# A fused graph convolution and mixture of experts: the Theta product as 32-row tiles

## The chip, the core and the metric

One NeuronCore of a Trainium2 chip. The metric is the device time of one launch in microseconds, median of the runs. TensorE, VectorE, ScalarE, GpSimd and the SP queue run in parallel, each in its own program order, and wait for each other by semaphores only.

## What is computed

The input `x` is 16 batches of 256 channels ("nodes" here) by 16 x 16. A layer norm over the channels comes first, then an attention-weighted graph convolution per batch, with a residual; then every one of the 4096 tokens goes to two of eight experts. The convolution is what the change touches:

```python
prod2 = jnp.einsum('bnt,btm->bnm', lhs2, rhs2)
S = jnp.einsum('kj,bij->bik', V_s, jax.nn.sigmoid(prod2 + b_s))
S = _col_softmax(S)
for k in range(cheb.shape[0]):
    r = jnp.einsum('mn,bmn,bmft->bnft', cheb[k], S, x)
    out = out + jnp.einsum('bnft,fo->bnot', r, Theta[k])
sg = jax.nn.relu(out)
tc = conv_general_dilated(sg.transpose(0, 2, 1, 3), tw, ...)
y = jax.nn.relu(res + tc)                       # res: 1x1 convolution of x
x = x + ((y - mu) / jnp.sqrt(var + 1e-05) * gamma + beta)
```

The kernel multiplies by Theta ahead of the sum over nodes: `z = x Theta[k]` per node, then the sum over nodes with `cheb[k] * S`.

## The kernel before

All data of the convolution is float32 and stays in SBUF; a batch lies as two halves of 128 partitions (8 values of t times 16 features) by 256 nodes. The batches go through a software pipeline: `step(f, q)` is run on every engine for f = -1 to 17, and each engine's `step` is a list written by hand. In step f four batches are worked on at once: `a = f + 1` (its attention logits: L460, L479), `f` (softmax, Theta product, graph convolution: L415, L403, L434, L496), `k = f - 1` (time convolution `y`, layer norm, residual: L424 to L426, L443, L489, L509) and `d = f - 2` (token norm and routing: L452, L469, L520). Beside this, each step loads four 128x512 pieces of expert weights and splits them in a high and a low bfloat16 half: the SP queue loads (L300), ScalarE rounds (`split_hi`, L616), VectorE subtracts (`split_lo`, L930), and the next load of the same buffer waits for the subtraction (`s_wlo`). The steps are unrolled by two inside a loop of the engines.

On TensorE a step's order is: L415 logits of the softmax, one Theta matmul, L424 to L426 `y`, one Theta matmul, L434 transposes of the probabilities, L443 mean, L452 token transposes, L460 attention rows, L469 router, two Theta matmuls (L403), L479 attention product, L489 variance, L496 graph convolution (eleven of twelve), L509 transposes of the row rstd, L520 ranks, the twelfth of L496.

A Theta matmul (`z_part`) takes 128 rows of `xn`, as weights, and the block-diagonal `thB`, 128 x 384: block t holds the 3 x 16 columns of Theta for that t's 16 rows, all else in it is zero. ScalarE copies each result from PSUM (`z_copy`, L620). VectorE's step begins with the end of the batch before (L911, L913, L915), then L938 softmax maximum, L955 scaling of the probabilities, L962 token norm, L970 centring, L975 the three products with `cheb`, L985 the bias of the attention, and from L873 to L877 a reciprocal square root by Newton steps with the router's top two between its links. GpSimd has the power for the token norm (L1165), a copy of the attention operands (L1145) and four scatters of token rows to DRAM (L1157).

Of the kernel before, what the change touches and what calls it, by code (L numbers as in the profile page):

```python
# [33 lines left out]
P = 128  # L34
B = 16
# [17 lines left out]
POOL_SET = 11  # L53
# [23 lines left out]
def metaformer_kernel(nc, xin, pack, wall, ebc, out):  # L77
    with ExitStack() as ctx:
# [40 lines left out]
        qqs = [carve(96).rearrange("p (h m t) -> p h m t", h=2, m=3) for _ in range(2)]  # L119
# [234 lines left out]
        def _(pe):  # L354
# [44 lines left out]
            def z_part(f, q, nt, h):  # L399

                if nt == 1:
                    pe.wait_ge(s_zc, 4 * f + h + 1)
                pe.matmul(bank[2 + h][:, 0:KC * P], xn[q][:, h, nt * P:(nt + 1) * P], thB,  # L403
                          start=True, stop=True).then_inc(s_z, 1)

            def step(f, q):
                a, f, k, d = batches(f)
                p = 1 - q
                if f is not None:
# [27 lines left out]
                if k is not None:  # L437

                    pe.wait_ge(s_yc, k + 1)
                    if not first(k):  # L440
                        pe.wait_ge(s_x1, k)
                    for h in range(2):
                        last = pe.matmul(bank[6][:, 0:N], const("avg"), y[:, h, :], start=(h == 0), stop=(h == 1))  # L443
                    last.then_inc(s_mean, 1)
# [10 lines left out]
                if a is not None:  # L455

                    pe.wait_ge(s_xn, a + 1)
                    pe.wait_ge(s_qs, a + 1)
                    for h in range(2):
                        last = pe.matmul(bank[5][0:3 * T, 0:N], qqs[p][:, h].rearrange("p m t -> p (m t)"), xn[p][:, h, :],  # L460
                                         start=(h == 0), stop=(h == 1))
                    last.then_inc(s_lr, 1)
# [9 lines left out]
                if f is not None:  # L472
                    z_part(f, q, 1, 0)
                    z_part(f, q, 1, 1)
                if a is not None:

                    pe.wait_ge(s_lrc, a + 1)
# [3 lines left out]
                    last.then_inc(s_pr, 1)  # L481
# [10 lines left out]

                def gconv(h, parts):
# [93 lines left out]
        def _(act):  # L587
# [30 lines left out]
            def z_copy(f, nt, h):  # L618
                act.wait_ge(s_z, 4 * f + 2 * nt + h + 1)
                act.activation(z[:, nt, h].rearrange("p k c -> p (k c)"), bank[2 + h][:, 0:KC * P], ACT.Copy).then_inc(s_zc, 1)  # L620

            def step(f, q):
# [5 lines left out]
                if f is not None:  # L628
# [5 lines left out]
                    z_copy(f, 0, 0)  # L634
                if k is not None:
                    act.wait_ge(s_y, k + 1)
                    act.activation(y.rearrange("p h n -> p (h n)"), bank[5][:], ACT.Relu, bias=biasT).then_inc(s_yc, 1)
                if f is not None:
                    z_copy(f, 0, 1)
                if a is not None:  # L640
                    normalise(xn[p], a).then_inc(s_xn, 1)
# [3 lines left out]
                if a is not None:  # L645
                    act.wait_ge(s_lr, a + 1)
                    act.activation(lr[0:T, 0, :], bank[5][0:T, 0:N], ACT.Copy)
                    act.activation(lr[0:T, 1, :], bank[5][2 * T:3 * T, 0:N], ACT.Copy).then_inc(s_lrc, 1)
# [5 lines left out]
                if f is not None:  # L654
                    z_copy(f, 1, 0)
                    z_copy(f, 1, 1)
# [50 lines left out]
        def _(dve):  # L707
# [215 lines left out]
            wlo_f = wlo_x[:, 0:E * WCH * 512]  # L923
            whi_f = whi[:].rearrange("p e c -> p (e c)")

            def split_lo(f, j):

                dve.wait_ge(s_whi, 4 * f + j + 1)
                at = bass.ds((4 * f + j) * 512, 512)
                tt(wlo_f[:, at], stage[j], whi_f[:, at], ALU.subtract).then_inc(s_wlo, 1)  # L930

            def step(f, q):
# [24 lines left out]
                if d is not None:  # L957
# [6 lines left out]
                    last.then_inc(s_tn, 1)  # L964
                if k is not None:
                    if not first(k, 3):
                        dve.wait_ge(s_x1s, 16 * (k - 2))
                    split_lo(k, 0)
                    dve.wait_ge(s_mean, k + 1)
                    tt(cen, y, bank[6][:, 0:N].unsqueeze(1).broadcast_to([P, 2, N]), ALU.subtract).then_inc(s_cen, 1)  # L970
                if f is not None:
                    dve.wait_ge(s_st, f + 1)
                    ch = const("cheb").rearrange("p (k c) -> p k c", k=KC)
                    for kc in range(KC):
                        last = tt(am[:, kc].rearrange("p m n -> p (m n)"), bank[0][:], ch[:, kc, :], ALU.mult)  # L975
                    last.then_inc(s_a, 1)
# [3 lines left out]
                if k is not None:  # L980
                    for j in range(1, 4):
                        split_lo(k, j)
# [266 lines left out]
```

## Time and profile before

| what | us |
|---|---|
| median of 3 runs (834.04 to 835.14) | 834.83 |
| the profiled execution, its own time | 837.63 |
| its span in the profile | 835.7 |
| TensorE, streams busy | 736.1 (88%) |
| TensorE, weight loads | 612.5 (73%) |
| VectorE | 592.4 (71%) |
| ScalarE | 424.4 (51%) |
| GpSimd | 240.5 (29%) |

The span goes from the first instruction to the last; the execution's own time has some 2 us more around it. The convolution's loop runs to about 358 us, the experts from about 400 us on. A float32 matmul stands in the trace as two instructions of stream and two of weight load, so counts there are twice those of the code. Busy time of TensorE is a bad measure of how well it is used, since streams overlap; starts are the better one.

### The profile page before, as it was taken

What the parts mean: (1) busy time and instruction counts of PE and PEld (TensorE: products, weight loads), DVE (VectorE), ACT (ScalarE), POOL (GpSimd) and SP (SyncE); (2) the same over time, 40 slices, a digit from 0 to 9 for tenths busy, and PEclk for the clock granted to TensorE, in tenths of its full rate; (3) what the DMA queues carried; (4) which work ended last, traced back from release to release, by engine and by line L of the source; (5) the groups of instructions that cost most, each with busy time, mean ns of one, the idle gap of its engine ahead of it and who ended that gap; (6) DMA issues with size and microseconds to landing.
All of it is one profiled execution on the core that took longest, in us unless ns stands there. A gap on an engine that the chain in (4) does not pass through costs nothing.

```text
span 835.7 us, 19527 instructions
## 1 busy us (share of the span) xinstructions
PE 736.1 (88%) x5289; PEld 612.5 (73%) x5290; DVE 592.4 (71%) x1925; ACT 424.4 (51%) x1063; POOL 240.5 (29%) x234
## 2 busy tenths in 40 slices
PE   1759999999999999931989999999999999998772
PEld 1646777777777777721779899998998899986562
DVE  6943788878888888864367777777777777776453
ACT  2415555555565556411645556666555555564450
POOL 4300022222233222233023333333333333333222
PEclk9879999999999999975899999999999999999887
DMA  9000233322323342215724565555454555446441
GB/s 329 22 27 1 75 93 113 99 88 88 101 91 108 105 121 93 89 55 176 96 41 76 83 89 88 88 79 87 82 86 84 85 85 84 78 88 88 66 65 20
DMA packets 59447, 73.40 MB, mean 88 GB/s; under 512 B 4945, under 2 KB 48977, under 8 KB 59281
## 3 DMA queue, kind: packets, MB, share of 16 engines
q1 hardware_dynamic: 44928, 53.77, 28.0%
q0 software_dynamic: 13392, 18.10, 12.3%
q10 hardware_dynamic: 1088, 1.07, 0.4%
q8 instruction: 19, 0.31, 0.1%
q14 instruction: 20, 0.16, 0.1%
HBM read 48.24 MB, written 24.68 MB: 87 GB/s over the span
## 4 chain that ended last, share of the span: by engine, by line
PE 46%; issue 31%; POOL 8%; DVE 7%; DMA 5%; DVEq 1%; POOLq 1%; ACT 0%; SPq 0%; ACTq 0%
PE bank L562 21%; PE bank L579 21%; POOL xbuf L1157 7%; PE bank L535 2%; DMA o<-work 2%; DVE work L754 2%; DMA o<-wlo_x,work 1%; DMA wlo_x<-xin 1%; DVE work L730 1%; DMA work<-xbuf 1%; POOL work L1192 0%; POOL work L1145 0%; PE bank L415 0%; DVE work L1109 0%; PE bank L460 0%
## 5 line engine op out<-in xcount | busy, mean ns | idle before, releaser
L698 ACT ACTIVATE work<-bank,cst 128x256 bf16<-128x256 f32 (+1 forms) x312 | 156.3, 501 | 173.7 <-PE bank L562 173.7
L579 PE MATMUL bank<-whi,work 128*128 x1136 | 194.6, 278 | 6.7 <-issue 4.9
L562 PE MATMUL bank<-wlo_x,whi 128*128 128x256 bf16 (+1 forms) x1248 | 195.3, 266 | 0.1
L562 PE MATMUL bank<-wlo_x 128*128 128x256 bf16 (+1 forms) x624 | 162.2, 266 | 0.0
L579 PE MATMUL bank<-wlo_x,work 128*128 x568 | 157.6, 277 | 0.0
L699 ACT ACTIVATE bank<-bank,cst 128x256 f32<-128x256 f32 (+1 forms) x312 | 149.9, 480 | 0.0
L1085 DVE TENSOR_TENSOR work<-bank,work 128x512 bf16<-128x512 f32 (+1 forms) x156 | 96.3, 639 | 55.2 <-ACT bank L699 55.0
L579 PEld LDWEIGHTS bank<-whi,work 128*128 128x128 bf16 x1136 | 112.3, 100 | 23.9 <-issue 9.5
L562 PEld LDWEIGHTS bank<-wlo_x,whi 128*128 x1248 | 117.6, 99 | 15.2 <-issue 0.4
L496 PE MATMUL bank<-work 128*128 128x256 f32 x384 | 90.5, 386 | 0.0
L1192 POOL TENSOR_TENSOR work<-work,mvh 128x2 f32<-128x2 f32 (+1 forms) x39 | 31.9, 817 | 195.8 <-DVE work L1103 172.8
L496 PEld LDWEIGHTS bank<-work 128*128 128x128 f32 x384 | 70.5, 190 | 8.6 <-issue 0.3
L1165 POOL TENSOR_TENSOR work<-work 128x2 f32<-128x2 f32 x16 | 12.8, 800 | 219.2 <-DVE work L921 219.2
L1196 POOL DMA_INDIRECT o<-wlo_x,work x36 | 56.6, 1573 | 52.3 <-DVE wlo_x L1114 44.1
L1157 POOL DMA_INDIRECT xbuf<-work x64 | 64.2, 1003 | 21.9 <-issue 17.3
L1196 POOL DMA_INDIRECT o<-work x35 | 55.0, 1572 | 49.5 <-DVE work L1114 44.6
L562 PEld LDWEIGHTS bank<-wlo_x 128*128 x624 | 61.7, 99 | 6.9
L579 PEld LDWEIGHTS bank<-wlo_x,work 128*128 128x128 bf16 x568 | 56.7, 100 | 7.5
L1097 DVE TENSOR_TENSOR work<-work,bank 128x256 f32<-128x256 f32 x71 | 29.9, 421 | 35.9 <-PE bank L579 30.9
L403 PE MATMUL bank<-work 128*128 128x384 f32 x128 | 50.3, 497 | 0.0
L535 PE MATMUL bank<-cst,work 128*128 128x128 f32 x144 | 24.1, 288 | 27.9 <-DMA work<-xbuf 26.4
L1109 DVE SCALAR_TENSOR_TENSOR work<-work 128x256 f32<-128x256 f32 x71 | 31.6, 481 | 14.1 <-POOL work L1192 14.1
(199 smaller groups left out, 1179.7 us busy)
## 6 DMA issues: line engine op xcount, KB each, us to landing
work<-ebc SPq DMA_DIRECT2D x39, 384.0 KB, 7.0
work<-wall SPq DMA_DIRECT2D x48, 256.0 KB, 3.1
work<-xbuf SPq DMA_DIRECT2D x35, 260.0 KB, 2.7
wlo_x<-xin SPq DMA_DIRECT2D x4, 1024.0 KB, 11.5
cst<-wall SPq DMA_DIRECT2D x16, 256.0 KB, 3.2
o<-wlo_x SPq DMA_DIRECT2D x16, 256.0 KB, 2.2
cst<-pack SPq DMA_DIRECT2D x1, 2033.0 KB, 13.3
xbuf<-pad ACTq DMA_DIRECT2D x4, 260.0 KB, 3.9
```

The costliest lines, as they stand in the source:

```text
L403: pe.matmul(bank[2 + h][:, 0:KC * P], xn[q][:, h, nt * P:(nt + 1) * P], thB, start=True, stop=True).then_inc(s_z, 1)
L496: last = pe.matmul(bank[4][:, h * N:(h + 1) * N], z[:, n % 2, h, n // 2, :], am[:, n // 2, n % 2, :], start=(n == 0), stop=(n == 2 * KC - 1))
L535: last = pe.transpose(bank[4][:, d * TILE + a * P:d * TILE + (a + 1) * P], xrow[q][:, a, d * P:(d + 1) * P], ident)
L562: last = pe.matmul(hp, wt[:, col:col + P], xt[q][:, d, 0:w], start=(n == 0), stop=(n == 5))
L579: last = pe.matmul(bank[6 + a][:, 0:N], ht[p][:, c, a * P:(a + 1) * P], wt[:, col:col + N], start=(n == 0), stop=(n == 3 * FC - 1))
L698: act.activation(hhi[q][:, c, 0:w], hp, ACT.Gelu, bias=b)
L699: last = act.activation(hp, hp, ACT.Gelu, bias=b)
L1085: tt(hlo[q][:, 2 * h:2 * h + 2, 0:ws], bank[h][:].rearrange("p (c k) -> p c k", c=2)[:, :, 0:ws], hhi[q][:, 2 * h:2 * h + 2, 0:ws], ALU.su ...
L1109: stt(r[:, a, :], r[:, a, :], mrs[:, a:a + 1], be, ALU.mult, ALU.add)
L1157: pool.indirect_dma_start(out=xbuf, out_offset=bass.IndirectOffsetOnAxis(idx[p][:, h, s:s + 1].bitcast(U32), 0), in_=rows[p][:, h, s, :], ...
L1192: pool.tensor_tensor(mrs[:, 0:w], mvv[:, 0:w], mvh[:, 0:w], ALU.pow).then_inc(s_mpw, 1)
L1196: pool.indirect_dma_start(out=out, out_offset=bass.IndirectOffsetOnAxis(xrow[o][:, a, N + 1:N + 2].bitcast(U32), 0), in_=yo[p][:, a, :], i ...
```

## The change

- The Theta product is cut into four row tiles of 32 rows (two values of t), each 128 nodes by 96 columns, in four PSUM banks (2 to 5): sixteen matmuls, all of them right behind `y`, in place of four at three places. The four copies on ScalarE go by tile and are spread over its step.
- The result of `y` goes to bank 6, which holds the mean and the transposed row rstd too; `y` therefore waits for `s_x1` of the batch before.
- The order of TensorE behind the probabilities' transposes is new: token transposes, mean, router, attention rows, variance, attention product, graph convolution.
- The attention rows are computed as 112 columns, so that the operands of the attention product lie at partitions 0 and 32, and its two halves go to two banks (1 and 5).
- The low halves of the expert weights are computed on GpSimd and no longer on VectorE; the copy of the attention operands comes after the matmul that reads them (one buffer in place of two). The bias of the attention is added in two halves between links of the Newton chain, and the products with `cheb` stand around the centring.

```diff
-            def z_part(f, q, nt, h):
-                if nt == 1:
-                    pe.wait_ge(s_zc, 4 * f + h + 1)
-                pe.matmul(bank[2 + h][:, 0:KC * P], xn[q][:, h, nt * P:(nt + 1) * P], thB,
-                          start=True, stop=True).then_inc(s_z, 1)
+            thq = thB.rearrange("p (k r c) -> p k r c", k=KC, r=4)
+
+            def theta(f, q):
+                for nt in range(2):
+                    for h in range(2):
+                        for r in range(4):
+                            at = slice(32 * r, 32 * r + 32)
+                            zp = bank[2 + r][:, (2 * nt + h) * KC * 32:(2 * nt + h + 1) * KC * 32]
+                            last = pe.matmul(zp.rearrange("p (k c) -> p k c", k=KC), xn[q][at, h, nt * P:(nt + 1) * P],
+                                             thq[at, :, r, :], start=True, stop=True)
+                            if nt == 1 and h == 1:
+                                last.then_inc(s_z, 1)
...
-                    z_part(f, q, 0, 0)
                 if k is not None:
                     pe.wait_ge(s_sg, k + 1)
+                    if not first(k):
+                        pe.wait_ge(s_x1, k)
                     for h in range(2):
-                        yp = bank[5][:, h * N:(h + 1) * N]
+                        yp = bank[6][:, h * N:(h + 1) * N]
...
                 if f is not None:
-                    z_part(f, q, 0, 1)
+                    theta(f, q)
...
-                    for jt in range(2):
-                        last = pe.matmul(bank[1][:, jt * N:(jt + 1) * N], lr[0:T, 1, jt * P:(jt + 1) * P], lr[0:T, 0, :],
-                                         start=True, stop=True)
+                    for h in range(2):
+                        last = pe.matmul(bank[5][0:7 * T, 0:N], qqs[:, h].rearrange("p m t -> p (m t)"), xn[p][:, h, :],
+                                         start=(h == 0), stop=(h == 1))
...
+                    for jt in range(2):
+                        at = slice(2 * T * jt, 2 * T * jt + T)
+                        last = pe.matmul(bank[1 if jt == 0 else 5][:, 0:N], lr[at, 1, jt * P:(jt + 1) * P], lr[at, 0, :],
+                                         start=True, stop=True)
...
-            def z_copy(f, nt, h):
-                act.wait_ge(s_z, 4 * f + 2 * nt + h + 1)
-                act.activation(z[:, nt, h].rearrange("p k c -> p (k c)"), bank[2 + h][:, 0:KC * P], ACT.Copy).then_inc(s_zc, 1)
+            def z_copy(f, r):
+                act.wait_ge(s_z, 4 * f + r + 1)
+                zr = z.rearrange("p n h k c -> p (n h k) c")[:, :, 32 * r:32 * r + 32]
+                act.activation(zr, bank[2 + r][:, 0:4 * KC * 32].rearrange("p (g c) -> p g c", c=32), ACT.Copy).then_inc(s_zc, 1)
...
             def step(f, q):
...
+                if k is not None:
+                    if not first(k, 3):
+                        pool.wait_ge(s_x1s, 16 * (k - 2))
+                    if d is not None:
+                        pool.wait_ge(s_tn, k)
+                    for j in range(4):
+                        split_lo(k, j)
                 if a is not None:
-                    if not first(a):
-                        pool.wait_ge(s_lr, a)
-                    stage_qq(a + 1, q)
+                    pool.wait_ge(s_lr, a + 1)
+                    stage_qq(a + 1)
```

Where instructions move, in the order as built. TensorE, one step of the loop, from `y` on (L424 to L426; behind the change L432 to L434), before:

```order
L403 MATMUL bank<-work 128x384
L434 MATMUL bank<-cst,work 128x128 x4
...
L443 MATMUL bank<-work,cst 128x256 x2
L452 MATMUL bank<-cst,work 128x128 x4
...
L460 MATMUL bank<-work 48x256 x2
L469 MATMUL bank<-cst,work 128x8 x4
...
L403 MATMUL bank<-work 128x384
...
L403 MATMUL bank<-work 128x384
L479 MATMUL bank<-work 128x256 x2
L489 MATMUL bank<-cst,work 128x16 x4
```

and with the change, with what each waits for (in the new numbers L408 is Theta, L443 the probabilities, L453 the tokens, L460 the mean, L468 the router, L478 and L497 the attention, L488 the variance):

```order
L432 MATMUL bank<-work 128x256 [waits x1]
...
L408 MATMUL bank<-work 128x96 x16
L443 MATMUL bank<-cst,work 128x128 [waits prob]
...
L453 MATMUL bank<-cst,work 128x128 [waits tok_norm,exp]
...
L460 MATMUL bank<-work,cst 128x256 [waits y]
...
L468 MATMUL bank<-cst,work 128x8 [waits tokT]
...
L478 MATMUL bank<-work 112x256 [waits z]
...
L488 MATMUL bank<-cst,work 128x16 [waits router_logits,square]
...
L497 MATMUL bank<-work 128x256 [waits lr]
```

The tile matmuls stand in one block ahead of the transposes, the mean has moved behind the token transposes, and the attention product behind the variance. GpSimd, one step of the loop, with the change (L1177 the subtractions, which stood on VectorE as L930; L1165 the two small copies; L1184 the scatters):

```order
L1192 TENSOR_TENSOR work<-work 128x2 [waits tok_var]
...
L1177 TENSOR_TENSOR wlo_x<-work,whi 128x512
...
L1177 TENSOR_TENSOR wlo_x<-work,whi 128x512
...
L1177 TENSOR_TENSOR wlo_x<-cst,whi 128x512
...
L1177 TENSOR_TENSOR wlo_x<-work,whi 128x512
...
L1165 COPY work<-work 128x2x2x16 x2
L1184 DMA xbuf<-work 35072x260 [waits route_rows,pool_constants]
```

Four subtractions now stand between the power and the scatters of the same step.

## Rows read from the trace of the kernel before

**Rows 1.** By stretch: length; busy us (count) of PE, PEld, DVE, ACT, POOL; PEclk; DMA.

```profile
94.18:336.32 242.14, 242.13 (x1197) 187.34 (x1196) 197.64 (x820) 137.53 (x299) 59.63 (x74) 1.00 0.32 97
206.00:224.61 18.61, 18.61 (x93) 14.44 (x92) 15.23 (x65) 10.56 (x23) 4.88 (x6) 1.00 0.35 99
```

**Rows 2.** Timeline of TensorE, one step: start, us to the last end, form, count.

```profile
206.00 1.89 PE L415 MATMUL bank<-work,cst 128*128 128x256 f32 x8
207.73 0.81 PE L403 MATMUL bank<-work 128*128 128x384 f32 x2
208.37 0.59 PE L424 MATMUL bank<-work 128*128 128x256 f32 x2
...
210.96 0.81 PE L403 MATMUL bank<-work 128*128 128x384 f32 x2
211.75 0.66 PE L434 MATMUL bank<-cst,work 128*128 128x128 f32 x4
...
213.65 1.06 PE L460 MATMUL bank<-work 128*48 128x256 f32 x4
214.64 1.06 PE L469 MATMUL bank<-cst,work 128*128 128x8 f32 x8
215.56 1.54 PE L403 MATMUL bank<-work 128*128 128x384 f32 x4
217.02 1.13 PE L479 MATMUL bank<-work 16*128 16x256 f32 x4
218.08 1.07 PE L489 MATMUL bank<-cst,work 128*128 128x16 f32 x8
218.99 5.00 PE L496 MATMUL bank<-work 128*128 128x256 f32 x22
223.83 0.38 PE L509 MATMUL bank<-cst,work 128*128 128x128 f32 x2
```

**Rows 3.** Timeline of VectorE, the same step; in brackets the idle time before and its releaser.

```profile
205.63 0.87 DVE L911 SCALAR_TENSOR_TENSOR work<-work,cst,bank 128x256 f32<-128x256 f32 x2 [0.55 <-PE bank L509]
...
206.88 0.87 DVE L913 SCALAR_TENSOR_TENSOR wlo_x<-work,cst,wlo_x 128x256 f32 x2
...
208.83 0.67 DVE L938 TENSOR_REDUCE work<-bank 128x2 f32<-128x512 f32 x1
...
211.61 0.74 DVE L962 TENSOR_SCALAR work<-wlo_x,work 128x256 f32 x2
...
219.18 0.19 DVE L873 TENSOR_SCALAR work<-bank 128x32 f32<-128x32 f32 x1 [0.30 <-PE bank L489]
...
223.30 0.29 DVE L877 COPY work<-work 128x256 f32<-128x256 f32 x1
```

**Rows 4.** Timeline of ScalarE, the same step.

```profile
212.19 1.08 ACT L594 ACTIVATE work<-wlo_x,work 128x256 f32 x2
213.75 0.60 ACT L644 ACTIVATE work<-bank 128x512 f32<-128x512 f32 x1 [0.48 <-PE bank L452]
...
215.80 0.63 ACT L653 ACTIVATE work<-work 128x512 f32<-128x512 f32 x1 [0.29 <-PE bank L469]
```

**Rows 5.** GpSimd, groups of instructions by line: busy us, mean ns, idle before.

```profile
L1140 POOL TENSOR_SCALAR work<-wlo_x,work 128x256 f32<-128x256 f32 x8 | 11.6, 1452 | 17.6 <-DVE work L747 17.6
...
L1145 POOL COPY work<-work 128x64 f32 x12 | 3.1, 257 | 0.0
```

**Rows 6.** DMA issues of the page: KB each, us to landing.

```profile
work<-wall SPq DMA_DIRECT2D x48, 256.0 KB, 3.1
```

**Rows 7.** Weight loads by line, 90 to 360 us: busy us, mean ns, idle before.

```profile
L489 PEld LDWEIGHTS bank<-cst,work 128*128 128x128 f32 x112 | 13.6, 191 | 4.6 <-issue 4.3
...
L479 PEld LDWEIGHTS bank<-work 16*128 16x128 f32 x52 | 8.6, 184 | 7.9 <-issue 7.1
```

**Rows 8.** By stretch as in rows 1, before the loop runs full.

```profile
57.00:60.40 3.40, 1.43 (x6) 0.66 (x4) 0.69 (x1) 1.11 (x3) 0.24 (x1) 1.00 0.00 0
60.50:63.80 3.30, 3.08 (x7) 2.52 (x8) 0.00 (x0) 0.17 (x1) 0.00 (x0) 0.50 0.00 0
```

More of the change, by code:

```diff
@@ L52 @@
 WORK = 15360 - XTAIL
-POOL_SET = 11
+POOL_SET = 10
 RSQRT_MAGIC = float(0x5F3759DF)
@@ L436, in step @@
                     last.then_inc(s_st, 1)
[L437 to L444, printed above, removed]
                 if f is not None:
@@ L454, in step @@
                     last.then_inc(s_tt, 1)
-                if a is not None:
-                    pe.wait_ge(s_xn, a + 1)
-                    pe.wait_ge(s_qs, a + 1)
+                if k is not None:
+                    pe.wait_ge(s_yc, k + 1)
                     for h in range(2):
-                        last = pe.matmul(bank[5][0:3 * T, 0:N], qqs[p][:, h].rearrange("p m t -> p (m t)"), xn[p][:, h, :],
-                                         start=(h == 0), stop=(h == 1))
-                    last.then_inc(s_lr, 1)
+                        last = pe.matmul(bank[6][:, 0:N], const("avg"), y[:, h, :], start=(h == 0), stop=(h == 1))
+                    last.then_inc(s_mean, 1)
                 if d is not None:
@@ L654, in step @@
                 if f is not None:
-                    z_copy(f, 1, 0)
-                    z_copy(f, 1, 1)
+                    z_copy(f, 1)
+                if a is not None:
+                    act.wait_ge(s_lr, a + 1)
+                    act.activation(lr[0:3 * T, 0, :], bank[5][0:3 * T, 0:N], ACT.Copy)
+                    act.activation(lr[0:3 * T, 1, :], bank[5][4 * T:7 * T, 0:N], ACT.Copy).then_inc(s_lrc, 1)
+                if f is not None:
+                    z_copy(f, 2)
                 if a is not None:
@@ L964, in step, with multiply @@
                     last.then_inc(s_tn, 1)
+                ch = const("cheb").rearrange("p (k c) -> p k c", k=KC)
+                def multiply(kc):
+                    if f is not None:
+                        if kc == 0:
+                            dve.wait_ge(s_st, f + 1)
+                        last = tt(am[:, kc].rearrange("p m n -> p (m n)"), bank[0][:], ch[:, kc, :], ALU.mult)
+                        if kc == KC - 1:
+                            last.then_inc(s_a, 1)
+                multiply(0)
                 if k is not None:
-                    if not first(k, 3):
-                        dve.wait_ge(s_x1s, 16 * (k - 2))
-                    split_lo(k, 0)
                     dve.wait_ge(s_mean, k + 1)
                     tt(cen, y, bank[6][:, 0:N].unsqueeze(1).broadcast_to([P, 2, N]), ALU.subtract).then_inc(s_cen, 1)
[L971 to L976, printed above, removed]
+                multiply(1)
                 if d is not None:
@@ L979, in step, with add_bias @@
                     dve.tensor_copy(lg, bank[7][:, 2 * C:2 * C + 2 * E].rearrange("p (h e) -> p h e", h=2)).then_inc(s_lgc, 1)
-                if k is not None:
-                    for j in range(1, 4):
-                        split_lo(k, j)
-                if a is not None:
-                    dve.wait_ge(s_pr, a + 1)
-                    tt(sig, bank[1][:], const("bs"), ALU.add).then_inc(s_t1, 1)
+                multiply(2)
+                def add_bias(jt):
+                    if a is not None:
+                        if jt == 0:
+                            dve.wait_ge(s_pr, a + 1)
+                        last = tt(sig[:, jt * N:(jt + 1) * N], bank[1 if jt == 0 else 5][:, 0:N],
+                                  const("bs")[:, jt * N:(jt + 1) * N], ALU.add)
+                        if jt == 1:
+                            last.then_inc(s_t1, 1)
                 dve.drain()
@@ L988, in step @@
                     dve.wait_ge(s_var, k + 1)
-                if d is not None or k is not None:
+                if d is None and k is None:
+                    add_bias(0)
+                    add_bias(1)
+                else:
                     for n in range(links):
```

56 lines of the change are left out of this document (31 added, 25 removed).

## The prediction

> **What bounds the kernel now.** I began with the busy time by stretch [rows 1]: from 94.18 to 336.32 us, thirteen steps of the convolution loop, TensorE was busy for 242.13 of 242.14 us and VectorE for 197.64. A step is 18.61 us. A busy TensorE need not be at its peak, so the timeline of one step comes next [rows 2]; there the distance from one start to the next is what a piece costs. Line numbers are those of the kernel before; `e` is the start of L509 (223.83, and 18.61 earlier 205.22), `s` that of L434. The other chain that matters is VectorE's [rows 3]: it closes the batch before (L911, L913), takes the softmax maximum (L938) and scales the probabilities that L434 waits for. L434 starts at 211.75, 0.15 us after the Theta matmuls ahead of it have streamed (210.96 + 2 x 0.32), so the two chains end almost together: TensorE bounds the step, and VectorE stands right behind it. What follows the loop is not touched and keeps its time.
>
> A change of 0.2% (1.7 us) is about what can be told from none here. Fifteen steps (f = 1 to 15) have both a Theta product and a batch ahead of it, so that is 0.11 us a step. At f = 0 nothing is gained: TensorE waits for the softmax there.
>
> **The change on TensorE, part by part.** The step of [rows 2] splits into pieces. Theta costs 0.64 (from 207.73), 0.79 (from 210.96, with that wait of 0.15) and 1.46 (from 215.56), together 2.89. L460 costs 0.99, L479 1.06. What is left, 18.61 - 2.89 - 0.99 - 1.06 = 13.67 us, stays.
>
> *Theta in tiles.* Four matmuls of 384 columns become sixteen of 96 columns over 32 rows. Each float32 matmul stands in the trace as two pairs of weight load and stream. A stream of 256 columns takes 0.216 (L496: 22 in some 4.75), so one of 96 columns 0.081. The loads are dearer: in L489, where only 16 columns stream, eight pairs take 0.91 us, 0.114 each. Nothing in this trace shows two row groups at work together, so I bound it. Lowest: four tiles load and stream side by side, a quarter of the present 2.58, 0.64 us. Highest: all 32 loads stand one behind the other, 32 x 0.114 = 3.65. [...] The stretch is 2.2 us; by the bounds 0.9 or 3.9.
>
> *The other light matmuls.* L460 becomes a product of 112 columns, nearly the whole array, and I put it at 0.92 for 0.99. L479's two 16-row matmuls go to two row groups and banks; if half of one hides, 0.85 for 1.06 (bounds 0.65 and 1.06).
>
> *New waits.* The `y` matmuls now share bank 6 with the row rstd, so they wait for x1 of the batch before. L911 starts 0.42 after e, and L913 ends at 207.75 [rows 3], e + 2.53; TensorE comes there at e + 2.51, and its first load then stands exposed: 0.19 with the signal. Queued behind that wait on TensorE are `y`, Theta and all the rest; the softmax does not wait for them. After L434 ScalarE copies the transposed tokens (0.60), normalises (1.08), copies Theta (some 0.49) and squares (0.63) [rows 4], and TensorE's products alternate with these. Laid out from s, with both sets of transposes through at 0.66 + 0.45: copy done at 1.7, xn at 2.8, square at 3.8, where the products that want them could have started 0.10, 0.14 and 0.14 earlier. Together 0.57, between 0 and 1.0 (one more copy of 0.49 in front).
>
> Sum: 13.67 + 2.2 + 0.92 + 0.85 + 0.57 = 18.21 us, 0.40 less than 18.61.
>
> **What moves to other engines.** The low half of the expert weights (four subtractions of 128x512 a step) goes from VectorE to GpSimd. VectorE loses that work between L962 and L873, a stretch that ends no chain, so I count no gain. Two bias additions of half the width move into the chain from L873 to L877, which L509 waits for. That chain ran 4.4 us (219.18 to 223.59) beside L496's eleven matmuls (4.8), and now the 0.85 of the product that follows the variance lies beside it too; two additions at some 0.4 each (L911's spacing) fit into that. Nothing is counted; with the cover gone it would be up to 0.8 a step.
>
> GpSimd's order becomes power, four subtractions, two small copies, four scatters. It was busy for 4.88 of 18.61 us [rows 1], so there is room for the work. The subtractions wait for L962, which ends at e + 7.13, in the new step s - 0.3. Their price is not in the trace: L1145 copies 64 columns in 0.26, and L1140 takes 1.45 for 256, so 2.9 for 512 at most [rows 5]. I take 1.4, nearer to the copy, whose eightfold is 2.1 with the start counted eight times. Who waits: the SP queue loads the next weights into the same buffers, 3.1 us to landing [rows 6], and ScalarE must begin its last rounding of them by s + 11.0, or the ReLU behind it on ScalarE comes late, and with it `y`. So the last subtraction may end at s + 7.8, which is 2.0 us for each of four; at 1.4 it ends at s + 5.3. Nothing is counted.
>
> So 15 x 0.40 = 6.0 us. The profiled execution took 837.63 us, 2.8 over the median of the runs (834.83); it would take 831.6, and the median **828.8 us**, with 825 to 833 as this case's own range (a stretch of 2.0 to 2.45 us).
>
> **Rivals.**
> *All four tiles side by side.* Theta's stretch is 0.9, and TensorE reaches L434 ahead of the softmax. For it: the tiles use different rows and different banks. Against it: a tile's own two loads still follow each other. The gain has a cap, since the chain of [rows 3] lets L434 start no sooner than 211.75 - 205.22 = 6.53 after e, where the forecast has 2.51 + 0.19 + 2.59 + 2.2 = 7.49; and the next transposes then wait some 0.2 for L962. That is 0.75 more a step, 1.15 x 15 = 17 us in all: 817.5. [...]
>
> *Loads one behind the other* (the other sign). Place: the Theta stretch. Price: 3.9 for 2.2, so 1.7 - 0.4 = 1.3 a step, 19 us over today: 854. It decides from a stretch of 2.6 us on. For it: a load of 16 rows takes 184 ns and one of 128 rows 191 [rows 7], so narrow tiles make no load cheaper, and there are 32 where there were 8. Against it: the loads go to different rows of the array. [...]
>
> [...]
>
> *GpSimd late.* At 2.9 us the last subtraction ends at s + 11.3, 3.5 us past the limit: 15 x 3.1 over today, some 881. It decides from 2.0 us on.
>
> **How the numbers follow.** Forecast 0.42; all side by side 0.16; loads in sequence, in part or in full, 0.22; clock 0.12; GpSimd 0.08, mostly little past its limit. Faster by over 0.2%: 0.42 + 0.16 and 0.02 of the clock's, 0.60. Within 0.2%: 0.04 of the clock's and 0.03 of GpSimd's, 0.07. Slower: 0.22 + 0.06 + 0.05 = 0.33. The range of 8 in 10 goes from the cap of the first rival, 817, to the full price of the second, 854; outside lie most of GpSimd's case and the edges of the others.
>
> **What would show it.** Right: the tile matmuls between `y` and the transposes take about 2.2 us; a step takes 18.2; the transposes don't wait for the probabilities; the granted clock stays at 1.00; GpSimd's subtractions take about 1.4 us and ScalarE never waits for a weight load. Wrong: tile loads 0.11 apart over 3.6 us; TensorE idle ahead of the transposes, with VectorE as releaser; a clock of 0.50 in the loop; ScalarE idle ahead of its rounding.

## The result, and the profile after

The changed kernel took 810.88 us (median of 4 runs, 810.03 to 815.18) beside 834.79 for the kernel before on the same chip: ratio 0.9725, 95% interval 0.969 to 0.976. Forecast were 828.8 with a range from 817 to 854: the sign was right, the size was not, and the time lies below the range. In this section `e` is the start of L516 (L509 before) and `s` that of L443 (L434 before); the new line numbers are some ten higher.

First the page's busy times, over a span of 808.9 us:

```profile
PE 709.8 (88%) x5673; PEld 603.7 (75%) x5674; DVE 556.7 (69%) x1877; ACT 417.1 (52%) x1063; POOL 314.4 (39%) x314
```

VectorE lost 36 us of busy time and GpSimd took on 74. TensorE still shows 88%, so that number says nothing of where the time went; the timeline of a step does. This is TensorE's, from one `e` to the next start of L422, with the columns of [rows 2]:

```profile
213.19 0.44 PE L516 MATMUL bank<-cst,work 128*128 128x128 f32 x2
...
214.03 1.89 PE L422 MATMUL bank<-work,cst 128*128 128x256 f32 x8
215.84 0.70 PE L432 MATMUL bank<-work 128*128 128x256 f32 x2
...
218.63 1.15 PE L408 MATMUL bank<-work 32*128 32x96 f32 x32
219.80 0.66 PE L443 MATMUL bank<-cst,work 128*128 128x128 f32 x4
220.54 0.63 PE L453 MATMUL bank<-cst,work 128*128 128x128 f32 x4
...
222.91 1.11 PE L478 MATMUL bank<-work 128*112 128x256 f32 x4
223.86 0.96 PE L488 MATMUL bank<-cst,work 128*128 128x16 f32 x8
224.88 0.70 PE L497 MATMUL bank<-work 16*128 16x256 f32 x4
225.51 5.01 PE L503 MATMUL bank<-work 128*128 128x256 f32 x22
230.37 0.39 PE L516 MATMUL bank<-cst,work 128*128 128x128 f32 x2
...
231.16 0.59 PE L422 MATMUL bank<-work,cst 128*128 128x256 f32 x2
```

Read the distances between starts. The Theta stretch is 219.80 - 218.63 = 1.17 us; before, its three places cost 2.89 [rows 2]. The attention product (L497) costs 225.51 - 224.88 = 0.63 for 1.06. This step takes 231.16 - 214.03 = 17.13, the next 17.28; the steady mean is 17.22 for 18.61. From the token transposes (L453) to the next `e` it is 9.83 with everything close together; from `e` to L453 it is 7.35, and there stands the one visible gap: the transposes of the probabilities take 0.49 where nothing waits (e2_same_rows, below), but L453 starts 0.74 after their start. Who is late there is VectorE (columns as in [rows 3]):

```profile
213.66 0.87 DVE L921 SCALAR_TENSOR_TENSOR work<-work,cst,bank 128x256 f32<-128x256 f32 x2 [0.53 <-PE bank L516]
...
214.91 0.88 DVE L923 SCALAR_TENSOR_TENSOR wlo_x<-work,cst,wlo_x 128x256 f32 x2
215.88 0.16 DVE L902 TENSOR_TENSOR work<-work 128x2 f32<-128x2 f32 x1
...
216.20 0.75 DVE L925 BATCH_NORM_STATS2 work<-wlo_x 128x6 f32 x2
216.86 0.67 DVE L939 TENSOR_REDUCE work<-bank 128x2 f32<-128x512 f32 x1
...
218.37 0.16 DVE L931 TENSOR_SCALAR work<-work 128x2 f32<-128x2 f32 x1
...
219.11 0.64 DVE L956 TENSOR_SCALAR work<-work 128x256 f32<-128x256 f32 x2
219.67 0.72 DVE L963 TENSOR_SCALAR work<-wlo_x,work 128x256 f32 x2
...
222.07 0.69 DVE L980 TENSOR_TENSOR work<-work,bank 128x512 f32<-128x512 f32 x1 [0.88 <-PE bank L460]
...
224.86 0.19 DVE L883 TENSOR_SCALAR work<-bank 128x32 f32<-128x32 f32 x1 [0.82 <-PE bank L488]
...
229.97 0.29 DVE L887 COPY work<-work 128x256 f32<-128x256 f32 x1
```

L956, which s waits for, ends at 219.75, and TensorE starts L443 at 219.80, just through with Theta; L963 (token norm) ends at 220.39, and L453 starts at 220.54. So from `e` on VectorE's row of x1 (L921, L923), statistics, maximum, softmax and token norm is what ends last. The two idle times of 0.88 and 0.82 are where `split_lo` was.

GpSimd, same step:

```profile
218.62 0.72 POOL L1192 TENSOR_TENSOR work<-work 128x2 f32<-128x2 f32 x1 [5.19 <-DVE work L931]
220.74 2.28 POOL L1177 TENSOR_TENSOR wlo_x<-work,whi 128x512 f32 x2 [1.40 <-DVE work L963]
...
224.09 1.15 POOL L1177 TENSOR_TENSOR wlo_x<-work,whi 128x512 f32 x1
```

A subtraction takes some 1.15 us here and 0.61 from start to start on VectorE; the last ends at s + 5.4. The SP queue's next weight loads wait for these subtractions, as they did for those on VectorE, but in the full loop ScalarE's roundings never stand still for a load.

The account of the two profiled executions: 837.63 before, less 19.7 in the loop (275.6 to 255.9 from its first L415 or L422 to its last), less 8.4 in the experts' part (439.1 to 430.7), plus 0.7 ahead of the loop and 0.5 between loop and experts: 810.7 for 810.81. The 8.4 do not belong to the change, as the repeats below show.

### The profile page after: what moved, and what is told of

Its sections match the earlier page's. It is cut to its first block, busy times and chain, and to the rows that moved or that the text cites. A ratio compares the mean times of both kernels' runs of the same rounds, so it can differ in the third digit from the quotient of the medians.

```text
span 808.9 us, 20331 instructions
## 1 busy us (share of the span) xinstructions
PE 709.8 (88%) x5673; PEld 603.7 (75%) x5674; DVE 556.7 (69%) x1877; ACT 417.1 (52%) x1063; POOL 314.4 (39%) x314
## 3 DMA queue, kind: packets, MB, share of 16 engines
q10 hardware_dynamic: 1088, 1.07, 0.4%
## 4 chain that ended last, share of the span: by engine, by line
PE 67%; DVE 11%; issue 6%; DMA 5%; ACT 5%; POOL 2%; DVEq 2%; ACTq 0%; SPq 0%; POOLq 0%
PE bank L586 21%; PE bank L569 21%; PE bank L503 10%; PE bank L422 2%; PE bank L542 2%; DMA o<-wlo_x,work 2%; DVE work L764 2%; DMA o<-work 2%; PE bank L497 1%; PE bank L443 1%; PE bank L453 1%; PE bank L408 1%; PE bank L432 1%; DMA wlo_x<-xin 1%; ACT work L628 1%
## 5 line engine op out<-in xcount | busy, mean ns | idle before, releaser
L569 PE MATMUL bank<-wlo_x,whi 128*128 128x256 bf16 (+1 forms) x1248 | 192.3, 264 | 0.1
L503 PE MATMUL bank<-work 128*128 128x256 f32 x384 | 92.4, 392 | 0.0
L503 PEld LDWEIGHTS bank<-work 128*128 128x128 f32 x384 | 71.6, 193 | 13.8 <-ACT work L628 4.0
L1184 POOL DMA_INDIRECT xbuf<-work x64 | 63.8, 996 | 22.1 <-issue 17.1
L1177 POOL TENSOR_TENSOR wlo_x<-work,whi 128x512 f32 (+1 forms) x48 | 54.9, 1158 | 23.7 <-DVE work L963 20.5
```

The costliest lines, as they stand in the source:

```text
L503: last = pe.matmul(bank[4][:, h * N:(h + 1) * N], z[:, n % 2, h, n // 2, :], am[:, n // 2, n % 2, :], start=(n == 0), stop=(n == 2 * KC - 1))
L569: last = pe.matmul(hp, wt[:, col:col + P], xt[q][:, d, 0:w], start=(n == 0), stop=(n == 5))
L1177: pool.tensor_tensor(wlo_f[:, at], stage[j], whi_f[:, at], ALU.subtract).then_inc(s_wlo, 1)
L1184: pool.indirect_dma_start(out=xbuf, out_offset=bass.IndirectOffsetOnAxis(idx[p][:, h, s:s + 1].bitcast(U32), 0), in_=rows[p][:, h, s, :], ...
```

## The experiments

One table first. "Step" is the steady one without a fall of the clock; "e to tokens" goes from `e` to the token transposes, as the median of eleven steps, "tokens to e" from there to the next `e`, without a fall; "falls" are stretches of 3.4 us at a granted clock of 0.50 in the last twelve steps of the profiled loop; "experts" is the time from the first expert transpose to the end. The times before are those of the same chip in the same session.

| kernel | us | before | ratio (95%) | step | e to tokens | tokens to e | falls | experts |
|---|---|---|---|---|---|---|---|---|
| before, first profile | 834.79 | | | 18.61 | 7.90 | 10.71 | 0 | 439.1 |
| b0_before | 831.69 | 832.83 | 0.9995 (0.996 to 1.003) | 18.61 | 7.90 | 10.71 | 0 | 429.4 |
| changed, first profile | 810.88 | 834.79 | 0.9725 (0.969 to 0.976) | 17.22 | 7.37 | 9.83 | 1 | 430.7 |
| a0_after | 813.12 | 835.04 | 0.9748 (0.971 to 0.978) | 17.22 | 7.37 | 9.83 | 0 | 432.8 |
| e1_untiled | 828.78 | 832.88 | 0.997 (0.994 to 1.000) | 18.14 | 8.37 | 9.79 | 1 | 433.2 |
| e2_same_rows | 841.29 | 832.88 | 1.012 (1.007 to 1.017) | 18.35 | 8.58 | 9.79 | 3 | 432.2 |
| e3_twice | 823.01 | 832.88 | 0.9887 (0.985 to 0.993) | 17.68 | 7.91 | 9.79 | 4 | 431.1 |
| e4_vector | 829.44 | 832.88 | 0.9959 (0.994 to 0.998) | 18.22 | 7.43 | 10.8 | 4 | 433.3 |
| e5_before_gpsimd | 829.48 | 832.83 | 0.9968 (0.994 to 1.000) | 18.63 | 7.92 | 10.71 | 0 | 435.6 |
| e6_order | 848.22 | 832.83 | 1.0171 (1.013 to 1.022) | 19.18 | 8.37 | 10.8 | 4 | 437.9 |
| e7_one_group | 825.61 | 832.83 | 0.9902 (0.986 to 0.995) | 17.60 | 7.35 | 10.25 | 4 | 435.8 |
| e8_max_first | 815.86 | 835.04 | 0.9768 (0.974 to 0.980) | 17.35 | 7.52 | 9.83 | 2 | 440.3 |
| v2_max_first | 822.37 | 835.04 | 0.9846 (0.980 to 0.989) | 17.36 | 7.52 | 9.83 | 2 | 438.7 |
| v3_gates_later | 823.10 | 831.76 | 0.9882 (0.983 to 0.994) | 17.42 | 7.58 | 9.83 | 3 | 439.5 |
| v4_gates_later | 806.27 | 831.76 | 0.9695 (0.966 to 0.973) | 16.98 | 7.16 | 9.83 | 0 | 431.5 |

(For e7, e8, v2, v3 and v4 steps differ by turns, and the table has the means of two. The steady step does not tell the whole time: in e2, e4, v2 and v3 the loop's first step, ahead of the last twelve, took 19 to 22 us for 15.2 in the changed kernel, with a mean granted clock of 0.57 in e2 and 0.82 in the changed kernel.)

**e1_untiled: the tiles taken back.**

```diff
-                        for r in range(4):
...
-                            last = pe.matmul(zp.rearrange("p (k c) -> p k c", k=KC), xn[q][at, h, nt * P:(nt + 1) * P],
-                                             thq[at, :, r, :], start=True, stop=True)
...
+                        pe.matmul(bank[2 + 2 * nt + h][:, 0:KC * P], xn[q][:, h, nt * P:(nt + 1) * P], thB,
+                                  start=True, stop=True).then_inc(s_z, 1)
```

> The changed kernel with Theta as four matmuls over all 128 rows again (384 columns each, one in each of the four banks), at the same place next to y; everything else as changed. Theory A, the tiles are what saves: the Theta stretch goes from 1.17 us back to about 4 x 0.64 = 2.6, and as TensorE reaches the transposes of the probabilities now within 0.1 us of the softmax, nearly all of it shows: 1.3 to 1.4 a step, 15 steps, 830 to 832 us. Theory B, the gain comes from the new order and the emptier VectorE, and the tiles are hidden behind the softmax: 811 to 814.

TensorE's timeline, the Theta matmuls and the next start:

```profile
225.58 2.74 PE L405 MATMUL bank<-work 128*128 128x384 f32 x8
228.16 0.60 PE L438 MATMUL bank<-cst,work 128*128 128x128 f32 x4
```

Whole, the stretch is 2.58 us, so the tiles save 1.41. A step grew by 0.92, less than theory A's 1.3: `s` came some 1.3 later, but the token transposes only 1.0, since they no longer wait for VectorE. Theory B falls: the tiles are worth 0.92 x 15 = 14 us of this kernel's time.

**e2_same_rows: four matmuls of a row group one behind the other.**

```diff
-                for nt in range(2):
-                    for h in range(2):
-                        for r in range(4):
+                for r in range(4):
+                    for nt in range(2):
+                        for h in range(2):
```

> The changed kernel with the sixteen tile matmuls in another order: all four of one row group one behind the other, then the next group. Theory A, loads run side by side only where neighbours in the program lie in different row groups: the 32 loads stand some 0.11 us apart, the stretch is 3.6 us instead of 1.17, 2.4 a step, about 847 us. Theory B, the row groups run from queues of their own whatever the order: as the changed kernel, 811. In between (four matmuls of a group hidden in part behind the next group): 820 to 840.

The same line by windows of 0.11 us: busy streams and loads and, in parentheses, how many of them run in the window (one that runs across a border counts on both sides). First the changed kernel:

```profile
218.62:218.73 0.11, 0.10 (x4) 0.10 (x4) 1.00 0.00 0
218.73:218.84 0.11, 0.11 (x8) 0.11 (x8) 1.00 0.00 0
218.84:218.95 0.11, 0.11 (x12) 0.11 (x8) 1.00 0.00 0
```

then this run:

```profile
217.18:217.29 0.11, 0.10 (x1) 0.10 (x1) 1.00 0.00 0
217.29:217.40 0.11, 0.11 (x2) 0.11 (x2) 1.00 0.00 0
217.40:217.51 0.11, 0.11 (x3) 0.11 (x2) 1.00 0.00 0
...
217.62:217.73 0.11, 0.11 (x5) 0.11 (x3) 1.00 0.00 0
217.73:217.84 0.11, 0.11 (x5) 0.11 (x4) 1.00 0.00 0
```

In the changed kernel four loads start in each window, one for each row group; the first four starts lie within 0.02 us. In this run one load starts in a window, until at 217.72, after five of the first group's eight pairs, the second group begins beside it; the four groups begin some 0.53 us apart, and the stretch is 2.64 us (217.19 to 219.83):

```profile
217.19 2.71 PE L408 MATMUL bank<-work 32*128 32x96 f32 x32
219.83 0.66 PE L443 MATMUL bank<-cst,work 128*128 128x128 f32 x4
220.32 0.60 PE L453 MATMUL bank<-cst,work 128*128 128x128 f32 x4
```

So within one row group the pairs of load and stream follow each other at 0.11 in either order. What matters is that neighbours in the program lie in different groups. Theory A has the reason right and the price too high (2.64 for 3.6): a group does start before the group ahead of it is through. Steps of 18.35 are still shorter than before; that the median is over it comes mostly from three falls and from the first step, 21.6 us for 16.2.

**e3_twice: the sixteen matmuls issued twice.**

```diff
-                    theta(f, q)
+                    theta(f, q, False)
+                    theta(f, q, True)
```

> The changed kernel with all sixteen tile matmuls issued twice, the second time into the same places. Theory A, the path to the transposes runs through the Theta stretch: one more stretch of tiles, 0.9 to 1.1 us, shows in full less the 0.1 by which the softmax ends later, 12 to 16 us over the changed kernel, 823 to 827. Theory B, the softmax on VectorE sets the step and the Theta stretch lies beside it with room to spare: under 3 us, 811 to 814.

```profile
224.64 2.04 PE L408 MATMUL bank<-work 32*128 32x96 f32 x64
226.61 0.66 PE L444 MATMUL bank<-cst,work 128*128 128x128 f32 x4
```

The stretch is 1.97 us, 0.80 more; a step grew by 0.46, as 0.3 are taken from the wait for the normalised tokens. With 0.46 x 15 = 6.9 us and three falls of the clock more than the first profile of the changed kernel (some 1.65 each), the 10 to 12 us over the changed kernel are accounted for. Between the theories: the stretch is on the path, but with 0.3 us of slack at its end.

**e4_vector: the subtractions back on VectorE.**

```diff
+                    split_lo(k, 0)
                     dve.wait_ge(s_mean, k + 1)
...
                 multiply(2)
+                if k is not None:
+                    for j in range(1, 4):
+                        split_lo(k, j)
```

(and the four on GpSimd left out)

> The changed kernel with the four subtractions for the low half of the expert weights back on VectorE: one ahead of the centring, three behind the third product with the polynomials. The prediction's step, VectorE loses work there in a stretch that ends no chain, so nothing is gained by the move: within 2 us of the changed kernel, 811 to 813. The rival: each takes 0.61 us on VectorE from one start to the next; the idle 0.88 ahead of the centring hides the first, the idle 0.82 ahead of the Newton chain hides 0.82 of 1.84; the chain then ends 1.0 us later, and the last convolution matmuls wait for it already by 0.24: 1.0 a step, 825 to 828.

VectorE's timeline:

```profile
216.90 0.68 DVE L940 TENSOR_TENSOR wlo_x<-work,whi 128x512 f32 x1
...
218.15 0.72 DVE L940 TENSOR_TENSOR wlo_x<-work,whi 128x512 f32 x1
218.96 0.19 DVE L883 TENSOR_SCALAR work<-bank 128x32 f32<-128x32 f32 x1
```

and TensorE's, at the end of the convolution:

```profile
218.46 5.02 PE L503 MATMUL bank<-work 128*128 128x256 f32 x22
224.34 0.44 PE L516 MATMUL bank<-cst,work 128*128 128x128 f32 x2 [0.87 <-DVE work L887]
```

L883 starts without any idle time ahead of it, and TensorE stands still for 0.87 us. The rival holds: 1.0 a step.

**e5_before_gpsimd: only that move, in the kernel before.** The same lines in GpSimd's step, ahead of `stage_qq`, as in the change; VectorE's calls are left out.

```diff
+                if k is not None:
+                    if not first(k, 3):
+                        pool.wait_ge(s_x1s, 16 * (k - 2))
+                    if d is not None:
+                        pool.wait_ge(s_tn, k)
+                    for j in range(4):
+                        split_lo(k, j)
                 if a is not None:
```

> The kernel before, with only the four subtractions for the low half of the expert weights moved to GpSimd. The prediction's step: they lie on VectorE in a stretch that ends no chain, and TensorE was busy throughout, so a step stays at 18.61 us (within 0.05). The rival, that the emptier VectorE alone brings its 1.0 us: 17.6 a step, 15 us less. A third: GpSimd beside VectorE makes VectorE's operations longer, and the softmax, which ended 0.15 after TensorE's work, comes later: 18.7 to 19.0.

18.63 us a step: nothing, as the prediction's step had it, for that order. The median (829.48 beside 832.83) can't be told from no change (interval to 1.0001). The third does not show either: beside GpSimd's subtractions (L1144, 211.81 to 216.3) VectorE's three products with `cheb` take 1.88 us from the first start to the last end, as in the kernel before.

**e6_order: both undone, the new order kept** (the edits of e1_untiled and e4_vector together).

> The changed kernel with both undone: Theta as four whole matmuls, and the subtractions on VectorE. What stays is the new order, y in the mean's bank and the attention product in two row groups. Theory A, the two savings don't add up one by one, since TensorE and VectorE take turns in bounding the step: from the softmax's end to the last convolution matmuls VectorE's chain rules (11.6 us with the subtractions on it), from there to the transposes TensorE does (7.9 with whole matmuls): 19.5 a step, slower than the kernel before by 0.9 x 15 = 13 us. Theory B, the costs add on the slower engine alone: 18.2 a step, 6 us under the kernel before. Theory C, the new order is worth nothing by itself: 18.6.

19.18, nearest to theory A. The two costs stand in different halves of the step, 1.0 from `e` to the tokens and some 0.95 from there to `e`, and add up to what both undone cost: 17.22 + 0.92 + 1.0 = 19.14. The order alone is thus slower than before by 0.57 a step. With either the tiles or the emptier VectorE it is faster (18.22 and 18.14 for 18.61), and the 17.22 need both.

**e7_one_group: the attention product in one row group.**

```diff
-                        at = slice(2 * T * jt, 2 * T * jt + T)
+                        at = slice(0, T)
```

> The changed kernel with both halves of the attention product in one row group (partitions 0 to 15) as before, still in two banks. Theory A, the two groups ran fully side by side and saved 1.06 - 0.63 = 0.43 us on TensorE; 0.24 of that is hidden where the last convolution matmuls wait for the Newton chain: 17.4 a step for 17.22, 3 us more. Theory B, all of it shows, since the copies and the chain behind it move too: 17.65 a step, 6.5 us more. Theory C, one row group does as well, and it was the banks that mattered: 17.2.

L497 costs 1.06 again (213.46 - 212.40), and 0.38 of the 0.43 show, so theory B is nearer; that is 5.7 us of the 12 by which the loop got longer (268.5 for 255.9 and 257.1). The rest is mostly the clock: in four of twelve steps the convolution behind it runs with a fall in it, as in this step, where the 22 instructions of L503 take 6.70 us instead of 5.01:

```profile
212.40 1.13 PE L497 MATMUL bank<-work 16*128 16x256 f32 x4
213.46 6.70 PE L503 MATMUL bank<-work 128*128 128x256 f32 x22
```

By windows (as in [rows 1]), ahead of the fall and with it:

```profile
207.32:213.46 6.14, 6.00 (x37) 4.76 (x37) 4.11 (x16) 4.58 (x10) 5.04 (x7) 1.00 0.40 98
213.46:220.26 6.80, 6.80 (x27) 5.73 (x27) 3.49 (x18) 3.32 (x7) 3.76 (x4) 0.75 0.42 144
```

TensorE was busy for 6.00 of 6.14 us before it fell, though with light products. The changed kernel has one such step in its first profile, the kernel before none:

```profile
177.91:196.73 18.82, 18.64 (x117) 15.02 (x116) 13.07 (x62) 10.11 (x23) 9.55 (x11) 0.91 0.31 104
```

**b0_before and a0_after: the two kernels again.**

> The kernel before once more, for what its loop and its expert part take from one execution to the next. The steps should take 18.61 us again. If the 8 us by which the expert part was shorter in the changed kernel's profile belong to the change, the expert part takes 439 us again; if they belong to the execution, it takes 431 to 436, and the time of the execution is lower by as much.

> The changed kernel once more, beside the kernel before on the same chip, for how much of the 24 us lies outside the loop. The loop should take 254 to 258 us (15 steps of 17.2, one or two falls of TensorE's clock of 1.6 each) for 275.7, about 20 less. If the rest belongs to single executions, its expert part takes anything from 429 to 437 us, and the ratio comes out near (833 - 20)/833 = 0.976; if the change also shortens the expert part, it takes 431 again and the ratio is 0.972 or lower.

The loops repeat: 275.8 for 275.6 us, and 257.1 for 255.9. The experts' part doesn't: 429.4 for 439.1 in the kernel before, 432.8 for 430.7 in the changed one. One part of that is a gap of TensorE in the second product of the first expert, behind which no engine or DMA is late ("issue"). In the first profile of the changed kernel it is

```profile
397.69 0.39 PE L586 MATMUL bank<-whi,work 128*128 x2 [1.07 <-issue]
```

1.07 us; in that of the kernel before it is 3.29, in both repeats there is none over 0.9, and in e8_max_first it is the longest but one:

```profile
403.55 0.61 PE L586 MATMUL bank<-whi,work 128*128 x2 [5.31 <-issue]
```

Of the 22 to 24 us between the medians, 18.7 to 19.7 are the loop. The other 2 to 5 are not settled: executions of either kernel differ by as much in the experts' part.

**e8_max_first, v2_max_first, v3_gates_later, v4_gates_later: what bounds the step now.** e8 puts the statistics behind the maximum; v2 also puts Theta ahead of `y` and ScalarE's copies of it ahead of `y`'s ReLU; v4 is the changed kernel with four gate operations moved out of the chain, and v3 is v2 with the same. The core of e8, of v2 (TensorE's part) and of v4:

```diff
                     ts(negmx, negmx, -0.5, None, ALU.mult).then_inc(s_nm, 1)
+                if d is not None:
+                    finish_x1(2, d)
```

```diff
                 if k is not None:
                     pe.wait_ge(s_sg, k + 1)
+                if f is not None:
+                    theta(f, q)
+                if k is not None:
                     if not first(k):
                         pe.wait_ge(s_x1, k)
```

```diff
                     if g is not None:
-                        gate_and_place(n, g, p)
+                        gate_and_place(n - 1, g, p)
```

> The changed kernel with VectorE's two batch-norm statistics (0.66 us) moved from ahead of the softmax maximum to right behind it, so that the softmax is through some 0.6 us earlier. Theory A, TensorE's own path (wait for x1, y, Theta) ends within 0.1 us of the softmax, and now bounds the transposes alone: under 0.1 a step, 0 to 2 us less. Theory B, the softmax alone bounds the step: up to 0.6 less a step, 9 us less.

> Theta in tiles ahead of y (it waits for the ReLU that empties bank 4, y alone waits for x1), the four copies of its result on ScalarE right behind the exponentials, and the statistics behind the maximum as in the run before. TensorE then spends the wait for x1 (0.33) on Theta, and ScalarE's copies (4 x 0.48) run beside y instead of between its copies for the later products, whose waits on TensorE (0.29, 0.22, 0.16 and 0.33 a step) shrink. Theory A: transposes 6.25 for 6.6 after e, some 0.3 of the waits gone, 16.6 a step, 9 us less than the changed kernel. Theory B: the Newton chain, for which the last convolution matmuls wait by 0.24, keeps the second half of the step as long as it is: 16.9, 5 us less. Theory C: the transposed tokens now wait for y's ReLU behind four copies on ScalarE, and nothing is gained or some is lost: 17.2 to 17.6.

> The changed kernel with four small operations of the router's gates (0.33 us, L902 to L905) taken out of VectorE's chain ahead of the statistics and the maximum, and put behind the maximum. Theory A, VectorE's chain from x1 over the statistics, GpSimd's power and the token normalisation bounds the step, since the transposes of the tokens wait for it by 0.29 a step and everything behind them on TensorE stands close: they start some 0.3 us earlier, 16.9 a step, 4 to 5 us less than the changed kernel. Theory B, TensorE's wait for x1 bounds it: 17.1 to 17.2, within 2 us.

> The same with Theta ahead of y, ScalarE's copies behind the exponentials and the statistics behind the maximum (the run v2_max_first). Theory A: x1 ends 2.6 us after e, the maximum starts at 2.85, probabilities are through by 5.9 and the normalised tokens by 6.6, so that TensorE, at 6.25 with y, is the one that bounds, and the transposes of the tokens start at 6.7 after e for 7.35 now: 16.55 a step, 10 us less, if the clock falls no oftener than in the changed kernel. Theory B, the clock: a shorter step with lighter work in the same place falls three times or oftener in fifteen steps, as in v2_max_first, 1.6 to 2.0 us each: 4 to 6 us of it are lost. Theory C, TensorE waits elsewhere instead (Newton chain, ScalarE's copies): 17.0 to 17.2.

In e8 `s` starts 0.1 earlier in every other step and 0.1 later in the rest, and the tokens 0.4 later there: not better, and neither theory had the reason. It stands on TensorE's timeline of e8, at the tokens:

```profile
219.59 0.66 PE L443 MATMUL bank<-cst,work 128*128 128x128 f32 x4
220.61 0.63 PE L453 MATMUL bank<-cst,work 128*128 128x128 f32 x4 [0.36 <-DVE work L966]
```

L966 is the token norm, which needs the statistics and GpSimd's power. On VectorE it stands idle for that power:

```profile
219.73 0.73 DVE L966 TENSOR_SCALAR work<-wlo_x,work 128x256 f32 x2 [0.20 <-POOL work L1195]
```

In v2 TensorE reaches `s` at e + 6.4 in every other step, near the plan, yet the tokens start at 7.3 or 7.7, so TensorE's own path is not the bound. Setting the statistics back sets back the power and the token norm, and these the tokens. v3, planned at 16.55, came to 17.42: with the gates out of the way its tokens still start at 7.3 or 7.8. v4 leaves the order and takes 0.33 us of other work out of that chain; its tokens start at 7.06 or 7.26 for 7.37, and it is the fastest version: 16.98 a step, 0.9695 of the kernel before, where the changed kernel had 0.9725 and 0.9748. By the steps that is 0.24 x 15 = 3.6 us; the intervals of the ratios overlap. Its TensorE:

```profile
214.87 1.15 PE L408 MATMUL bank<-work 32*128 32x96 f32 x32
215.95 0.66 PE L443 MATMUL bank<-cst,work 128*128 128x128 f32 x4
216.69 0.63 PE L453 MATMUL bank<-cst,work 128*128 128x128 f32 x4
```

Here the Theta stretch takes 1.08 us, so some 0.1 of the changed kernel's 1.17 is TensorE's wait for the softmax. That a step, from `e` to `e`, is by turns 0.2 (v4) to 0.5 (v3) longer than its neighbour was seen and not explained.

## Why the prediction missed

*The step that failed is the Theta stretch.* Its 2.2 us were the author's estimate between the two bounds: half of the 32 loads exposed, 16 x 0.114 = 1.82, and 0.39 for the two ends of the stretch. No run shows either term. The 0.114 was right: L489 has eight pairs in 0.91 us, with 16 columns streamed, and in e2_same_rows the pairs of a row group start 0.11 apart with 96, so this distance does not come from the columns streamed. In place of the sixteen loads the runs show eight: with four row groups by turns, streams of different groups run at once too, and only the eight pairs of one group queue up: 8 x 0.11 = 0.9, with the first load, the last stream and some 0.1 of waiting for the softmax 1.17 for 2.2. These 1.03 are the miss, 0.92 of them in the loads (0.90 for 1.82): the step as a whole was forecast 0.99 too long (18.21 for 17.22). The first rival, all four tiles side by side, is what happened: four loads begin within 0.02 us (218.63 to 218.65). As the matmuls of a group still queue, the gain over whole matmuls was 2.58 / 1.08, some 2.4 times, and not the four of the lower bound (0.64 us).

*The other terms.* The attention product took 0.63, just under its lower bound of 0.65, for 0.85: two row groups again hid each other wholly (in one row group it took 1.06). L478 took 0.95 for 0.92. The new waits were put at 0.57 and came to some 0.80 (17.22 - 13.67 - 1.17 - 0.95 - 0.63): with Theta this short, the tokens' transposes wait for VectorE by some 0.25, a wait that the sum had left out and the first rival had (0.2). The cap of that rival, s at e + 6.53 and a step of 17.46, came out as 6.63 and 17.22; of the size of the 0.24 between is the attention product's 0.22, and the smaller differences were not taken apart.

*"VectorE loses that work in a stretch that ends no chain."* True of the order before (e5_before_gpsimd, 18.63), and the wrong question for the new one, in which VectorE would have ended the second half of the step: there the move is worth 1.0 (e4_vector). The prediction took its chains from the step before and kept them while TensorE's part got shorter.

*What held.* TensorE bounded the step before. The bias additions cost nothing (the 22 instructions of L503 ahead of L516 take 4.86, before 4.84). GpSimd's subtraction was put at 1.4 and measured 1.16, the last ends at s + 5.4 for 5.3, and ScalarE never waits for a load in the full loop. The loads in sequence (the rival on the other side) did not come; its price, 3.9, was too high even for the order group by group (2.64). Of the chance given to the clock (0.12) a small part came true: no fall of the granted clock to 0.50, or one, in twelve steps, 1.6 us each; six of the experiments had three or four. What follows the loop kept its time as far as executions agree (60.3 and 60.8 us from the start of the loop's last L415 or L422 to the first expert).

*From 828.8 to 810.9.* The forecast stood on 15 x 0.40 = 6.0 us; steps of 17.22 give 15 x 1.39 = 20.9, so 813.9. The loop's own measured gain is 19.7 with a fall of the clock in it, and 18.7 in the repeat. What is left, 3 us, is of the size by which the parts outside the loop differ between executions. The same two pieces take the time below the range, whose lower end was the first rival's 817.5: 0.24 x 15 = 3.6 us of steps, and these 3.

## What to carry to other kernels

The tiles of 32 rows were worth it only with neighbours in the program in different row groups: the same sixteen matmuls took 1.08 us by turns (v4_gates_later) and 2.64 group by group (e2_same_rows), no better than four whole ones (2.58, e1_untiled). When two engines take turns in bounding a loop, cut the step at the points where they meet, here `e` and the token transposes, and ask for each half separately who ends it after the change; a relief that is worth nothing in the old order (0.0 us) can be worth 1.0 in the new one. And move nothing behind a long operation before following its result to the end: the statistics looked free to move and fed, over GpSimd, the transposes that everything waits for.

## What the runs showed of the hardware

- Four row groups begin their loads within 0.02 us (changed kernel, 218.63 to 218.65); pairs within one group follow each other at 0.11 us, for 96 columns of float32 (e2_same_rows). In the order by group, the next group begins some 0.53 us after the one ahead of it (217.19, 217.72, 218.25 and 218.77 in e2_same_rows).
- In e2_same_rows streams of different row groups did not start in the order of the program: the second group's first stream starts at 217.72, ahead of the last three of the first group's eight (217.83, 217.94 and 218.05, told apart by their spacing of 0.11 and by the signal that the last one carries), and its second, at 217.91, ahead of the last two. In the changed kernel's order by turns the first four streams start 0.007 us apart (218.630 to 218.650).
- A subtraction of 128x512 with float32 in, 0.61 us from start to start on VectorE (L930 of the kernel before), takes 1.15 on GpSimd (L1177 of the changed kernel).
- TensorE's clock fell to 0.50 for 3.4 us in a loop where TensorE was busy nearly throughout (6.00 of 6.14 us just ahead of one fall, e7_one_group): between 0 and 4 times in twelve steps of these kernels, 0 and 1 in two executions of the changed one. What decides the number is not shown.
- A gap without any releaser in TensorE's first expert, from none to 5.9 us (v2_max_first) over all runs, differs between executions of one kernel (3.29 us and none in the kernel before).
